# A graph-attention layer in split float32: the projection behind the scores two graphs later, both groups of transposes in one run

### What is the reference?

```python
q, k, v = heads(x @ Wq + bq), heads(x @ Wk + bk), heads(x @ Wv + bv)
probs = softmax(q @ k.T / sqrt(64) + where(adj, 0, -9e15))
ctx = (probs @ v) merged over the heads
out = layernorm(x + ctx @ Wf + bf)      # no scale, no shift, eps 1e-5
```

### What was edited?

On TensorE the projection of graph n-1 leaves the end of slot n; it stands in slot n+1, behind the scores. The transposed x moves from `a_ps` to `c_ps` and to the place right behind the transposed probabilities; the values move from `b_ps` to `a_ps`. ScalarE, VectorE and GpSimd keep their operations, in an order that follows TensorE's, and the waits follow the new PSUM places.

```diff
 # TensorE
             def slot(s):
                 if s.has(0):
                     scores(s)
+                if s.has(-2):
+                    projection(s)
                 if s.has(-1):
                     transposed_probs(s)
+                if s.has(4):
+                    transposed_x(s)
                 if s.qk():
                     qk_products(s, 0)
                     qk_products(s, 1)
                 if s.has(-1):
                     context(s)
                 if s.qk():
                     qk_products(s, 2)
-                if s.has(4):
-                    transposed_x(s)
                 if s.has(1):
                     values(s)
-                if s.has(-1):
-                    projection(s)
...
             def projection(s):
-                pe.wait_ge(ctx_lo_done, s.at(0))
-                if s.after(2):
-                    pe.wait_ge(resid_done, s.at(-1))
+                pe.wait_ge(ctx_lo_done, s.at(-1))
+                if s.after(3):
+                    pe.wait_ge(resid_done, s.at(-2))
...
             def transposed_x(s):
-                if s.qk():
-                    pe.wait_ge(qk_lo_done[0], s.at(3))
+                if s.after(-1):
+                    pe.wait_ge(qk_lo_done[CH - 1], s.at(2))
...
-                    last = nc.tensor.transpose(a_ps[:, cols], x_in[:, s.j, cols], ident[:])
+                    last = nc.tensor.transpose(c_ps[:, cols], x_in[:, s.j, cols], ident[:])
...
 # ScalarE, order in a slot
-  pt_hi, exps 0, qk_hi 0, qk_hi 1, exps 1, ctx_hi, exps 2, qk_hi 2, xt_hi, v_hi
+  exps 0, exps 1, pt_hi, xt_hi, qk_hi 0, exps 2, qk_hi 1, ctx_hi, qk_hi 2, v_hi
 # VectorE, order in a slot
-  resid, masked_max 0 1 2, pt_lo 0 1, bn_stats, qk_lo 0, bn_aggr, qk_lo 1, normed, ctx_lo, reciprocal, qk_lo 2, xt_lo, v_lo
+  v_lo, masked_max 0 1 2, resid, bn_stats, pt_lo 0, bn_aggr, pt_lo 1, xt_lo, qk_lo 0, normed, reciprocal, qk_lo 1, ctx_lo, qk_lo 2
```

More of the change, by code:

```diff
@@ L246, in slot @@
                     ja = (s.j + 1) % RING
-                    long_met(pool, s, adj_loaded[ja], 16)
+                    long_met(pool, s, consts_made, 1)
                     pool.wait_ge(adj_loaded[ja], s.turn(1, RING))
@@ L254, in slot @@
                     h = s.half(0)
-                    long_met(pool, s, mean_done, 1)
+                    long_met(pool, s, consts_made, 1)
                     pool.wait_ge(mean_done, s.at(-1))
@@ L308, in slot @@
             def slot(s):
+                if s.has(0):
+                    exps(s, 0)
+                    exps(s, 1)
                 if s.has(-1):
@@ L312, in slot @@
                         nc.scalar.copy(pt_hi[:, cols], pc_ps[:, cols]).then_inc(pt_hi_done[part], 1)
-                if s.has(0):
-                    exps(s, 0)
+                if s.has(4):
+                    act.wait_ge(xt_done, s.at(5))
+                    nc.scalar.copy(xt_hi[:, s.parity(0), :, s.half(0) * TOK:(s.half(0) + 1) * TOK],
+                                   c_ps[:, 0:HID].rearrange("p (c t) -> p c t", c=CH)).then_inc(xt_hi_done, 1)
                 if s.qk():
                     qk_hi(s, 0)
+                if s.has(0):
+                    exps(s, 2)
+                if s.qk():
                     qk_hi(s, 1)
-                if s.has(0):
-                    exps(s, 1)
                 if s.has(-1):
@@ L325, in slot @@
                     last.then_inc(ctx_hi_done, 1)
-                if s.has(0):
-                    exps(s, 2)
                 if s.qk():
                     qk_hi(s, 2)
-                if s.has(4):
-                    act.wait_ge(xt_done, s.at(5))
-                    nc.scalar.copy(xt_hi[:, s.parity(0), :, s.half(0) * TOK:(s.half(0) + 1) * TOK],
-                                   a_ps[:, 0:HID].rearrange("p (c t) -> p c t", c=CH)).then_inc(xt_hi_done, 1)
                 if s.has(1):
                     act.wait_ge(v_done, s.at(2))
-                    nc.scalar.copy(v_hi[:, s.half(1), :], b_ps[:, 0:HID]).then_inc(v_hi_done, 1)
+                    nc.scalar.copy(v_hi[:, s.half(1), :], a_ps[:, 0:HID]).then_inc(v_hi_done, 1)
             slots(act, slot, near=range(0, 9))
@@ L391, in slot @@
             def slot(s):
+                h = s.half(0)
                 if s.has(0):
+                    dve.wait_ge(v_hi_done, s.at(1))
+                    nc.vector.tensor_tensor(v_lo[:, h, :], a_ps[:, 0:HID], v_hi[:, h, :].bitcast(F32),
+                                            ALU.subtract).then_inc(v_lo_done, 1)
+                    long_met(dve, s, ones_made, 1)
                     dve.wait_ge(edges_done, s.at(1))
[L394 to L401, removed]
                     if s.after(1):
@@ L406, in slot @@
                     masked_max(s, 1)
-                    long_met(dve, s, keys_zeroed, 1)
+                    long_met(dve, s, ones_made, 1)
                     dve.wait_ge(scores_done[1], s.at(1))
                     masked_max(s, 2)
-                if s.has(-1):
[L411 to L414, removed]
@@ L415, in slot @@
                 if s.has(-2):
-                    h = s.half(0)
+                    dve.wait_ge(proj_done, s.at(-1))
+                    dve.wait_ge(x_bf_done, s.at(-1))
+                    nc.vector.tensor_tensor(resid[:, h, :], o_ps[:, 0:HID], x_bf[:, (s.j - 2) % RING, :],
+                                            ALU.add).then_inc(resid_done, 1)
                     dve.wait_ge(resid_done, s.at(-1))
                     nc.vector.bn_stats(stats[:], resid[:, h, :]).then_inc(stats_done, 1)
+                if s.has(-1):
+                    dve.wait_ge(pt_hi_done[0], s.at(0))
+                    nc.vector.tensor_tensor(pt_lo[:, 0:512], pc_ps[:, 0:512], pt_hi[:, 0:512].bitcast(F32),
+                                            ALU.subtract).then_inc(pt_lo_done[0], 1)
@@ new lines, in slot @@
+                if s.has(-2):
+                    long_met(dve, s, ones_made, 1)
+                    dve.wait_ge(stats_done, s.at(-1))
+                    nc.vector.bn_aggr(mean_var[:, h, :], stats[:]).then_inc(mean_done, 1)
+                if s.has(-1):
+                    dve.wait_ge(pt_hi_done[1], s.at(0))
+                    nc.vector.tensor_tensor(pt_lo[:, 512:768], pc_ps[:, 512:768], pt_hi[:, 512:768].bitcast(F32),
+                                            ALU.subtract).then_inc(pt_lo_done[1], 1)
@@ new lines, in slot @@
+                if s.has(4):
+                    dve.wait_ge(xt_hi_done, s.at(5))
+                    cols = slice(s.half(0) * TOK, (s.half(0) + 1) * TOK)
+                    nc.vector.tensor_tensor(xt_lo[:, s.parity(0), :, cols],
+                                            c_ps[:, 0:HID].rearrange("p (c t) -> p c t", c=CH),
+                                            xt_hi[:, s.parity(0), :, cols].bitcast(F32),
+                                            ALU.subtract).then_inc(xt_lo_done, 1)
@@ L419, in slot @@
                 if s.qk():
                     qk_lo(s, 0)
[L421 to L424, removed]
-                if s.qk():
-                    qk_lo(s, 1)
                 if s.has(-2):
@@ L432, in slot @@
                                             ALU.subtract, ALU.mult).then_inc(normed_done, 1)
+                if s.has(0):
+                    dve.wait_ge(exp_done, s.at(1))
+                    nc.vector.reciprocal(prob_inv[:, h, :], prob_sum[:, h, :]).then_inc(inv_done, 1)
+                if s.qk():
+                    qk_lo(s, 1)
                 if s.has(-1):
                     dve.wait_ge(ctx_hi_done, s.at(0))
-                    for h in range(2):
-                        rows = slice(HEAD * h, HEAD * (h + 1))
-                        last = nc.vector.tensor_tensor(ctx_lo[rows], pc3[rows, :, h * TOK:(h + 1) * TOK],
+                    for half in range(2):
+                        rows = slice(HEAD * half, HEAD * (half + 1))
+                        last = nc.vector.tensor_tensor(ctx_lo[rows], pc3[rows, :, half * TOK:(half + 1) * TOK],
                                                        ctx_hi[rows].bitcast(F32), ALU.subtract)
                     last.then_inc(ctx_lo_done, 1)
-                if s.has(0):
-                    dve.wait_ge(exp_done, s.at(1))
-                    nc.vector.reciprocal(prob_inv[:, s.half(0), :], prob_sum[:, s.half(0), :]).then_inc(inv_done, 1)
                 if s.qk():
                     qk_lo(s, 2)
[L445 to L455, removed]
             slots(dve, slot, near=range(-1, 9), turns=((2, -2), (2, -1)))
@@ L499, in qk_products @@
                         pe.wait_ge(xt_lo_done, s.at(4))
-                    else:
[L501 to L505, removed]
+                    if s.after(0):
+                        pe.wait_ge(v_lo_done, s.at(1))
+                    elif s.after(-1):
+                        pe.wait_ge(qk_lo_done[0], s.at(2))
+                elif i == 1 and s.after(-1):
+                    pe.wait_ge(qk_lo_done[1], s.at(2))
+                elif i == 2:
+                    if s.has(4):
```

(13 more changed lines are left out.)

### Where does the old version spend its time?

How to read it: one execution, slowest core, us unless ns; L and a number is a source line. 1 busy time by engine, 2 the same in 40 slices (tenths; PEclk the granted TensorE clock), 3 DMA queues, 4 the chain that set the end, 5 groups by cost and what they waited for, 6 DMA issues and landing times.

```text
span 1292.6 us, 29893 instructions
## 1 busy us (share of the span) xinstructions
PE 1254.1 (97%) x9222; PEld 1208.3 (93%) x9222; DVE 1076.8 (83%) x3539; ACT 913.9 (71%) x2885; POOL 457.0 (35%) x647
## 2 busy tenths in 40 slices
PE   4999999999999999999999999999999999999995
PEld 3999999999999999999999999999999999999994
DVE  5788888888888888888888888888888888888885
ACT  3777677677677777777767767767767777776773
POOL 1233333333333333333333333333333333333332
PEclk9999999999999999999999999999999999999998
DMA  4011111111111111111111111111111111111100
GB/s 125 21 39 46 44 38 42 47 38 38 51 38 38 51 38 38 51 38 38 50 39 38 46 43 38 44 45 38 42 47 38 38 51 38 38 47 42 39 26 25
DMA packets 58258, 55.24 MB, mean 43 GB/s; under 512 B 23808, under 2 KB 58240, under 8 KB 58240
## 3 DMA queue, kind: packets, MB, share of 16 engines
q1 hardware_dynamic: 58240, 55.01, 14.2%
HBM read 29.82 MB, written 25.17 MB: 43 GB/s over the span
## 4 chain that ended last, share of the span: by engine, by line
PE 77%; ACT 14%; DVE 7%; issue 1%; DMA 1%; SPq 0%; POOL 0%; POOLq 0%; ACTq 0%; DVEq 0%
PE o_ps L464 8%; PE pc_ps L489 6%; PE b_ps L466 6%; PE b_ps L465 6%; PE b_ps L464 6%; DVE ctx_lo L437 6%; PE o_ps L466 5%; PE o_ps L465 5%; ACT ctx_hi L324 5%; ACT k_hi L302 5%; ACT probs L286 4%; PE a_ps L464 4%; PE sc_ps L465 4%; PE a_ps L466 4%; PE sc_ps L466 4%; PE sc_ps L464 4%
## 5 line engine op out<-in xcount | busy, mean ns | idle before, releaser
L312 ACT CAST pt_hi<-pc_ps 128x512 fp32r<-128x512 f32 (+1 forms) x256 | 110.1, 483 | 308.9 <-PE pc_ps L489 308.9
L286 ACT ACTIVATE probs<-neg_scores,neg_max 128x128 f32<-128x128 f32 x768 | 302.4, 396 | 7.6 <-DVE neg_max L368 1.0
L266 POOL TENSOR_TENSOR probs<-probs,prob_inv 128x768 f32<-128x768 f32 x128 | 188.4, 1472 | 322.2 <-DVE prob_inv L442 322.2
L368 DVE CUSTOM_DVE_ANT_0 neg_scores<-sc_ps,edge_bias 128x128 f32<-128x128 f32 x768 | 172.5, 287 | 17.0 <-PE sc_ps L466 15.0
L244 POOL TENSOR_TENSOR x_bf<-x_in,out_bias 128x384 f32<-128x384 f32 x128 | 128.7, 1006 | 143.2 <-DVE resid L398 125.7
L437 DVE TENSOR_TENSOR ctx_lo<-pc_ps,ctx_hi 64x384 fp32r<-64x384 f32 x256 | 141.7, 553 | 26.6 <-ACT ctx_hi L324 24.9
L464 PE MATMUL o_ps<-wf_hi,ctx_hi 128*128 128x384 f32 x384 | 143.6, 374 | 9.1 <-DVE ctx_lo L437 5.2
L257 POOL TENSOR_SCALAR var_eps<-mean_var 128x1 f32<-128x1 f32 x128 | 28.4, 222 | 345.2 <-DVE mean_var L424 345.2
L286 ACT ACTIVATION_READ_ACCUMULATOR probs<-neg_scores,neg_max 128x1 f32 x768 | 145.2, 189 | 0.0
L464 PE MATMUL b_ps<-wv_hi,xt_hi 128*128 128x384 f32 x384 | 140.9, 367 | 0.7 <-DVE k_lo L385 0.7
L413 DVE TENSOR_TENSOR pt_lo<-pc_ps,pt_hi 128x512 fp32r<-128x512 f32 (+1 forms) x256 | 130.9, 553 | 0.5 <-ACT pt_hi L312 0.5
(11 more groups left out here) (101 smaller groups left out, 4103.9 us busy)
## 6 DMA issues: line engine op xcount, KB each, us to landing
x_in<-in_x_dram SPq DMA_DIRECT2D x128, 192.0 KB, 2.4
out_dram<-normed SPq DMA_DIRECT2D x128, 192.0 KB, 1.9
adj_in<-in_adj_dram SPq DMA_DIRECT2D x128, 16.0 KB, 2.0
stage_q<-in_L_gnn_Wq_dram SPq DMA_DIRECT2D x1, 576.0 KB, 4.0
stage_k<-in_L_gnn_Wk_dram SPq DMA_DIRECT2D x1, 576.0 KB, 5.1
stage_v<-in_L_gnn_Wv_dram SPq DMA_DIRECT2D x1, 576.0 KB, 6.3
stage_f<-in_L_gnn_Wf_dram SPq DMA_DIRECT2D x1, 576.0 KB, 7.3
bf_row<-in_L_gnn_bf_dram SPq DMA_DIRECT2D x1, 192.0 KB, 7.2
```

What stands on the lines that cost most here:

```text
L266: nc.gpsimd.tensor_tensor(p, p, r, ALU.mult).then_inc(probs_done, 1)
L286: last = nc.scalar.activation(probs[:, s.half(0), cols], neg_scores[:, cols], ACT.Exp, scale=-1.0, bias=neg_max[:, s.half(0), h:h + 1], ac ...
L312: nc.scalar.copy(pt_hi[:, cols], pc_ps[:, cols]).then_inc(pt_hi_done[part], 1)
L368: last = nc.vector.tensor_tensor_reduce(out=neg_scores[:, cols], in0=sc_ps[:, cols], in1=edge_bias[:, s.half(0), :], scale=-1.0, scalar=FL ...
```

### What were the times without the change?

| | |
|---|---|
| time, median of 3 runs | 1294.43 us (1294.23 to 1296.54) |
| the profiled execution: its span (its own time was not listed) | 1292.6 us |
| TensorE matmul busy | 1254.1 us (97%) |
| VectorE busy | 1076.8 us (83%) |
| ScalarE busy | 913.9 us (71%) |
| GpSimd busy | 457.0 us (35%) |
| granted TensorE clock, tenths, all slices but the last | 9 |
| `ctx_hi` copies on ScalarE, two per graph | mean 470 ns |
| weight loads of `o_ps` idle for `ctx_lo`, 127 times | 49.6 us in total |
| starts of the transposed probabilities, three slots in sequence | 608.74, 618.46, 628.22 us |

### What was predicted before the run?

TensorE was taken to set the pace at 9.74 us per graph: 9.74 - 0.30 - 0.08 = 9.36, plus 0.45 for the new wait, 9.81 us, or 9 us more in 128 graphs: 1303 us, range 1286 to 1320.

### Did it help?

Slower: a run takes 2.1% more time than it did.

The changed kernel took 1322.56 us (median of four runs, 1321.73 to 1322.99) against 1294.61 us for the kernel before (median of four): 28 us more, a ratio of 1.0212 with a 95% interval of 1.0198 to 1.0227.

The account below looks back on a forecast made before the run.

Parts of the forecast that it names:

- the direction: Whole kernel: slower, by 9 us in 128 graphs; chances 0.62 slower, 0.17 within 0.2%, 0.21 faster.
- The main cause: TensorE, even graphs' scores: new wait for `k_lo`, 0.8 us plus 0.1 restart once in two graphs, 0.45 per graph.
- One piece of that chain: ScalarE: `ctx_hi` starts near 0.4 us, counted from the start of the last context matmul, and takes 0.95.
- The gain of the move: TensorE, projection: its wait for `ctx_lo` and restart go, 0.33 us or an estimated 0.27 by graph, 0.30 in the sum.
- one of two such switches goes: TensorE, first product after transposes takes 0.26 us instead of 0.177; one fewer such switch saves 0.08 us per graph.
- The strongest way to the other side: VectorE reaches `k_lo` earlier, wait 0.4 us instead of 0.9: 9.56 us per graph, 1271 us; chance of faster 0.21.

### Why the direction was right and the size was not

The prediction forecast 1303 us, 9 us more, with 1320 as its upper bound; it was 1322.56, 28 us more. The main cause of the loss is that the scores of every second graph wait for the last `k_lo`, which costs 0.47 us per graph, more than the 0.30 that the projection's move gains.

**The main cause was forecast.** With the projection behind the scores nothing lies between the values and an even graph's scores any more, and these need the last `k_lo` of the slot just before, at the end of 5.43 us of back-to-back work on ScalarE and VectorE. Each even graph's scores stand 0.83 us and lose another 0.1 at restarting. When the scores of even graphs were made to read older q and k, so that this wait could not arise, the kernel took 1266.66 us, some 56 us less than the changed kernel and 30 us less than the kernel before on that chip. When only the projection was moved in the kernel before, it took 1353.65 us, 57 us more. The chain had been put together from the rows of before as 0.8 us of wait and 0.1 of restart, 0.45 us per graph; measured were 0.42 and 0.05 per graph, 0.47. One piece of that chain fitted without a reason: the forecast let `ctx_hi` start 0.4 us after the start of the last context product and gave none. In the slot looked at it started 0.44 us after it (606.28 to 606.72), held up by ScalarE's own copies and not by the context.

**The gain of the move was forecast too.** The projection's wait for `ctx_lo` and its restart were put at 0.30 us per graph. From the parts of the slot it was 0.196 of wait (from the values to the next part 1.866 us on the mean, against 1.670 at the odd graphs of the kernel in which only the projection was moved, where nothing waits) and 0.109 of restart (1.682 to 1.573): 0.30.

**The step that failed is "one of two such switches goes", put at 0.08 us less per graph.** A slot had two runs of transposes, each followed by products, and the change makes them one. The prediction read the first product after transposes, followed by the next only after 0.26 us instead of 0.177, as a cost of the switch. It had not looked at the other side of that start: the product is listed 0.08 us too early. Transposes take 0.108 us each wherever they stand. The transposes, the values and the first q/k product together took 0.573 + 0.247 + 1.145 + 1.670 = 3.635 us per graph before (without the wait) and 0.654 + 0.247 + 1.158 + 1.585 = 3.644 after. The term should have been +0.01 instead of -0.08: 0.09 us x 128, some 12 of the 19 us that the forecast lacked. Putting the transposes back into two runs, with the scores' wait taken away in both kernels, made the kernel 5.7 us faster, not slower.

**Another 0.05 us per graph was no term at all.** The sum took each remaining product at its old distance. After the change the scores without their restart, the second and third q/k products and the context take 1.077 + 1.078 + 1.070 + 1.058 = 4.283 us instead of 4.233: 0.05 x 128 = 6 us. These 36 products of 256 columns start some 0.119 us apart instead of 0.1175. The single run of transposes has a part in it: with the scores' wait gone they took 4.288 us with one run and 4.230 with the transposes put back into two. It is not all of it, for when only the projection was moved and both runs stayed, they took 4.255, 0.02 more than before. Why their distance changes stays open.

**The strongest way to the other side**, that VectorE would reach `k_lo` 0.5 us earlier, did not happen. The chain holds ScalarE's and VectorE's work back to back and leaves no idle time to be squeezed. Making the last chunk a q chunk with half the copy time didn't shorten it either: the kernel took 1332.99 us, 36 us more than the kernel before on that chip, because the longer chunk then came ahead of `ctx_lo` in the same two lists.

Summed up per graph: +0.47 for the scores' wait and restart, -0.30 for the projection's, +0.01 for the transposes, +0.05 for the products: 0.22 from the parts before rounding, or 28 us.

### What carries over to other kernels?

Work that stands between a producer and its consumer in an engine's list is a cushion, whatever it computes: before moving it, follow the chain of the instruction that will come up in its place, through every engine's list, and compare its end with the new start. Moving a wait pays only if what moves forward is ready; here both candidates hang on the tail of the same two lists, and the scores' piece is the later one. A cost that is read from one long step in a row of starts has to be checked against the step before it, over the whole group from one steady part to the next.

### What did the runs show of the hardware?

Products of the same shape don't keep one distance. The nine 256-column products of the context took 1.033 to 1.040 us in the three kernels with two runs of transposes in a slot (the kernel before, the one with the projection alone moved, and the one with the transposes put back into two runs), and 1.058 to 1.062 us in the three with one run. The granted clock was 0.992 to 0.996 in the first three and 0.990 to 0.994 in the others, too little for a difference of over 2%. A wait ahead of the scores makes no such difference: with one run of transposes the context took 1.062 us both without that wait and with the longest one, 0.98 us in every second graph. What sets the distance was not tried, and it stays open.
